# The residual x is added to finished output tiles on VectorE in two chosen slots, and no longer on GpSimd

## The chip, the cores and the metric

The kernel runs on one core of one Trainium2 chip. The metric is device time in microseconds (us) of one execution; lower is better. Three executions of the kernel before took 1524.72, 1524.98 and 1525.54 us, so its time is 1524.98 us (the median).

## What is computed

The layer works on x, 8 batches of 512 tokens with 512 features, all in float32. With xn the normalised rows of x, it computes `x + s * g`, where s is multi-head attention over xn (16 heads of 32 features) and g is SiLU of a mixture-of-experts block over xn (32 experts, 4 chosen for each token, limited capacity, and a shared expert):

```python
xn = _layernorm(x, axis=-1)
s = _L0_attn_ref(xn, L0_attn_Wqkv_w, L0_attn_Wqkv_b, L0_attn_out_w, L0_attn_out_b)
g = _silu(_L0_ffn_ref(xn, ...))
x = x + s * g
return x
```

The attention is the usual one:

```python
qkv = hidden_states @ Wqkv_w.T + Wqkv_b
q, k, v = (qkv[:, :, 0], qkv[:, :, 1], qkv[:, :, 2])
scores = jnp.einsum('bthd,bshd->bhts', q, k) * softmax_scale
attn = jax.nn.softmax(scores, axis=-1)
ctx = jnp.einsum('bhts,bshd->bthd', attn, v)
return ctx @ out_w.T + out_b
```

The change touches only the last addition, `x + ...`.

## The kernel before

The program has three stages: tokens (layer norm, router, shared expert), experts, and attention, which begins at about 610 us of the profiled span and which alone the change touches. Every float32 operand of a matmul is kept as a high part (rounded to the matmul's format) and a low part (the rest), so each product is three matmuls.

**Units, groups, slots.** The attention stage goes through 8 batches b; a batch has 4 groups j of 4 heads, and a head has 2 slots, each for half of the keys. So a group has slots s = 0 to 7, and a batch has 32 slots. In one slot, for the half unit at hand, the engines do this:

- TensorE: the scores `sc` (L1556); the weighted values `pv` of the half unit before (L1567); the scores `mx` for the maxima of the next group (L1545); then one piece of another product into one of two PSUM banks `aux`. In slots 0, 1, 2 and 7 that piece is x0, x1, x2, x3 (half a tile of the output projection, L1580, or of v, L1171); in 3 and 4 it is q, in 5 and 6 k of two groups later (L1161). Transposes of the maxima (L1534) come in slots 1 and 5.
- ScalarE: `probs` = exp of sc (L1288), in odd slots also the high part `p_hi` (L1294), parts of finished heads (L1301, L1304), high parts of q, k, v and the context, and once a batch SiLU of the tile `gate` (L1331).
- VectorE: in even slots the high part `p_hi` (L1391), in every slot the maxima `neg_max` (L1428), and in between `ctx_sum` (L1397), the norm of a finished group (L1403, slot 3), `ctx_lo` (L1407, slots 4 and 5 or so), low parts of q and k (L1144, slots 5 and 7), low parts of the maxima (`max_low`, L1423, slots 1 and 6), and for each half tile of output the two operations of `output` (L1414, L1418): bias is added in PSUM, then the product is multiplied into `gate`.
- GpSimd: the low part `p_lo` = probs - p_hi (L1505) in every slot, once a batch an accumulating DMA into `gate` (L1519), and the addition that the change moves (`result`, L1510).

**The residual.** `gate` holds the 4 tiles (512 features by 128 tokens each) of one batch of output. The halves of batch b - 1 are made in group j = 0 (slot 7) to j = 2 (slot 2). A tile is finished when its second half has been multiplied in, in slots 1 and 3 of groups 1 and 2. Behind its `p_lo` of these slots GpSimd waits for that (`aux_read`) and for the tile of x (`xin_loaded`; two buffers `xin`, loaded by SyncE), and adds x to the tile in place. The last batch is finished behind the loop.

**Who waits.** SyncE issues the loads and stores in a fixed order and waits in its queue. In group 1 the load of x for tile 2 stands behind the first addition (`y_done`), that for tile 3 behind the second. In group 2 the store of the whole of `gate` to the output (1 MB, L1259) waits for all four. Behind the store, in the same queue, stand two small DMAs (L1219) that copy the negative maxima into `q_stack`, for which `sc` of slot 0 of the next group waits; the same pair stands in group 1 with no store ahead of it. Buffers of probabilities are passed on by `phi_done`, `plo_done` and `pv_done`; the buffer mx is passed to TensorE by `mx_read`, which the maxima of the slot before set.

Of the kernel before, what the change touches and what calls it, by code (L numbers as in the profile page):

```python
# [10 lines left out]
ALU = mybir.AluOpType  # L11
# [6 lines left out]
B, S = 8, 512  # L18
# [947 lines left out]
def attention_stage(nc, keep, mem, ident, low, w_hi, w_lo, xT_hi, xT_lo, qk_bias, v_bias, o_bias, xT, x, acc_rows, out,  # L966
# [10 lines left out]
    def sb(name, shape, dt=F32):  # L977
        return mem.enter_context(nc.sbuf_tensor(name, shape, dt))
# [4 lines left out]
    def sem(name):  # L983
        return keep.enter_context(nc.semaphore(name))
# [9 lines left out]
    gate = sb("gate", [P, TT, D])  # L994
    stack = [[tile, sb(f"{a}_stack1", [K5, GH, S], F32R)] for a, tile in zip("qk", even)]
    xin = [sb("x_in0", [P, D]), xin1]
# [14 lines left out]
    aux_read = [sem(f"c_aux_read{i}") for i in range(2)]  # L1011
# [21 lines left out]
    xin_loaded = [sem(f"c_xin_loaded{i}") for i in range(2)]  # L1033
    gate_done = sem("c_gate_done")
    att_done = sem("c_att_done")
    y_done = sem("c_y_done")
# [18 lines left out]
    BANK = {"x0": 0, "max1": 0, "x1": 1, "x2": 0, "q": 1, "max0": 1, "k": 0, "x3": 1}  # L1055
# [8 lines left out]
    def product(j, n):  # L1064

        nth = 4 * j + n - 3
        if j == 0 and n < 3:
            return "v", 0, 1, n + 1
        if 0 <= nth < 2 * TT:
            return "out", -1, nth % 2, nth // 2  # L1070
        if j == 3 and n == 3:
            return "v", 1, 1, 0
        return "v", 1, 0, nth - 2 * TT

    def has(b, j, use):
        if not isinstance(b, int):
            return use[0] != "t"
        g = G * b + j
        if use[0] == "x":
            return 0 <= b + product(j, int(use[1]))[1] < B  # L1080
        if use[0] == "t":
            return g == G * B - 1
        return g + {"max1": 0, "max0": 1, "q": 2, "k": 2}[use] < G * B

    def earlier(b, j, use, bank=None):

        if not isinstance(b, int):
            per = 32 if bank is None else 16
            return per * b + (earlier(3, j, use, bank) - 3 * per)
        names = list(BANK)  # L1090
        count = sum(bank in (None, at) for at in PROLOGUE)
        for step in range(G * b + j + 1):
            for name in names if step < G * b + j else names[:names.index(use)]:
                count += has(step // G, step % G, name) and bank in (None, BANK[name])
        return count

    def made(b, j, use):

        return earlier(b, j, use) + 1

    def turn(b, j, use):

        return earlier(b, j, use, BANK[use])
# [5 lines left out]
    def opens(s, j):  # L1109

        return j == 0 and s in (5, 7)

    def before(b, j):
        return (b, j - 1) if j > 0 else (b - 1, G - 1)
# [271 lines left out]
    def vector(dve):  # L1386
# [23 lines left out]
        def output(b, half, tt, bank, ready):  # L1410
# [4 lines left out]
            if tt == 0 and half == 0:  # L1415
# [2 lines left out]
            dve.tensor_tensor(gate[:, tt, part], aux[bank][:, 0:W2], gate[:, tt, part], ALU.mult  # L1418
                              ).then_inc(aux_read[bank], 1)

        def max_low(pair, bank, g):
            dve.wait_ge(max_high_done, 2 * g + pair + 1)
            dve.tensor_tensor(neg_lo[pair][:], aux[bank][0:2 * TT, 0:P], neg_hi[pair][:].bitcast(F32),  # L1423
                              ALU.subtract).then_inc(aux_read[bank], 1)
# [18 lines left out]
        def step(b, j):  # L1443
            g = G * b + j
            first = isinstance(b, int) and g == 0

            def half_product(b2, j2, n):
                use = f"x{n}"
                if not has(b2, j2, use):
                    return  # L1450
                kind, ahead, half, at = product(j2, n)
                if kind == "v":
                    v_lo(dve, BANK[use], 2 * TT * (b2 + ahead) + TT * half + at, half, at)
                else:
                    output(b2 + ahead, half, at, BANK[use], made(b2, j2, use))

            for s in range(2 * GH):
                h, pair = divmod(s, 2)
                unit = GH * g + h
                if s == 6 and has(b, j, "max0"):  # L1460
                    max_low(0, BANK["max0"], g + 1)
                if s == 0 and j > 0:
                    half_product(*before(b, j), 3)
                if 0 < s < 4:
                    half_product(b, j, s - 1)
                if s == 5 and has(b, j, "q"):
                    qk_low(dve, 0, BANK["q"], g + 2, (j + 2) % G)
                if s == 7 and has(b, j, "k"):
                    qk_low(dve, 1, BANK["k"], g + 2, (j + 2) % G)
                if s == 3 and not first:  # L1470
                    normalise(g - 1, (j + 1) % 2)
                if s == 4 and j == 2:
                    ctx_low_part(g - 2, 0)
                if s == (5 if j == 2 else 4) and j != 1 and not first:
                    ctx_low_part(g - 1, (j - 1) % G)
                if pair == 0 or opens(s, j):
                    high_probs(unit, pair)
                if s == 0:
                    maxima(g, GH - 1, 1)
                elif follows(b, j, 1):  # L1480
                    maxima(g + 1, (s - 1) // 2, (s + 1) % 2)
                if s == 0 and j == 0 and not first:
                    half_product(*before(b, j), 3)
                if pair == 0 and (h >= 2 or not first):
                    head_out(unit - 2, g if h >= 2 else g - 1, (h - 2) % GH)
                if s == 1:
                    max_low(1, BANK["max1"], g)

        over_groups(dve, step)
        head_out(UNITS - 2, G * B - 1, 2)  # L1490
# [11 lines left out]
    def gpsimd(pool):  # L1502
        def low_probs(unit, pair):
            pool.wait_ge(phi_done[pair], unit + 1)
            pool.tensor_tensor(p_lo[pair][:], probs[pair][:], p_hi[pair][:].bitcast(F32), ALU.subtract  # L1505
                               ).then_inc(plo_done, 1)

        def result(b, tt):
            pool.wait_ge(xin_loaded[tt % 2], 16 * (2 * b + tt // 2 + 1))
            pool.tensor_tensor(gate[:, tt, :], gate[:, tt, :], xin[tt % 2][:], ALU.add).then_inc(y_done, 1)  # L1510

        def step(b, j):
            g = G * b + j
            for s in range(2 * GH):
                h, pair = divmod(s, 2)
                low_probs(GH * g + h, pair)
                if s == 2 and j == 3:
                    pool.wait_ge(acc_loaded, 16 * (b + 1))
                    pool.dma_start(gate[:], acc2_v[b], accum_op=ALU.add).then_inc(acc_added, 16)  # L1519
                if s in (1, 3) and j in (1, 2) and has(b, 1, "x0"):  # L1520
                    use = f"x{s - 1}"
                    pool.wait_ge(aux_read[BANK[use]], turn(b, j, use) + 1)
                    result(b - 1, product(j, s - 1)[3])

        over_groups(pool, step)
        for tt in range(TT):
            pool.wait_ge(last_gated, tt + 1)
            result(B - 1, tt)

    def tensor(pe):  # L1530
        def turn_maxima(g, pair, bank, free):
# [304 lines left out]
```

## Time and profile before

| | |
|---|---|
| time, median of 3 executions | 1524.98 us |
| the profiled execution, its own time | 1525.51 us |
| its span in the profile | 1523.8 us |
| TensorE matmuls busy | 1442.3 us, 95% of the span |
| VectorE busy | 1028.6 us, 68% |
| ScalarE busy | 936.2 us, 61% |
| GpSimd busy | 977.1 us, 64% |

The busy shares are means over three stages with different limits. In the attention stage one batch takes 109.9 us and looks like the next one, almost to the nanosecond, so one batch can be read for all; the batch whose groups 1 and 2 lie between 877 and 932 us is used below. In the timelines a row gives the start, the length and the instruction; the length of an instruction on VectorE or GpSimd includes time in which it has been issued and cannot go on. The start of an instruction can lie up to 0.1 us ahead of the end of the one before it.

### The profile page before, as it was taken

The numbers are of one execution on the slowest core, as the hardware profiler recorded it, in microseconds if no ns is written. First come the engines' busy times: TensorE is split into PE (matmuls) and PEld (weight loads), VectorE is DVE, ScalarE is ACT, GpSimd is POOL, SyncE is SP. The second block draws the span as 40 slices with busy tenths as digits, with TensorE's granted clock in tenths as the row PEclk, the third lists the DMA queues.
The fourth block names the chain that finished last, engine by engine and source line by source line (L and its number), as shares of the span: only waits on it lengthen the run. The fifth ranks groups of instructions, "written<-read, shape, count | busy, mean of one in ns | idle before, by whom it ended". The sixth has DMA issues, their size and how long they took to land.

```text
span 1523.8 us, 23337 instructions
## 1 busy us (share of the span) xinstructions
PE 1442.3 (95%) x7524; PEld 1158.6 (76%) x7524; DVE 1028.6 (68%) x1674; ACT 936.2 (61%) x1281; POOL 977.1 (64%) x590
## 2 busy tenths in 40 slices
PE   3999999998999999899999999999999999999986
PEld 2777777777888888766777777777778778778764
DVE  6776666532343222588788788888788887887784
ACT  3433333323555444377867877878778778778775
POOL 1444444444665764477688688687787687787775
PEclk9999999998999999999999999999999999999998
DMA  8244444627999996436446356346337347256243
GB/s 285 106 164 166 166 165 165 263 74 243 341 328 319 272 280 157 81 58 165 80 115 154 67 140 148 67 119 149 73 111 169 59 122 161 49 147 136 59 149 83
DMA packets 106365, 234.60 MB, mean 154 GB/s; under 512 B 19632, under 2 KB 20656, under 8 KB 101952
## 3 DMA queue, kind: packets, MB, share of 16 engines
q1 hardware_dynamic: 87344, 203.29, 45.2%
q0 software_dynamic: 18960, 30.52, 10.1%
q8 instruction: 35, 0.57, 0.2%
q14 instruction: 26, 0.21, 0.1%
HBM read 120.98 MB, written 61.97 MB: 120 GB/s over the span
## 4 chain that ended last, share of the span: by engine, by line
PE 78%; DVE 9%; issue 5%; ACT 3%; DMA 2%; POOL 1%; SPq 0%; DVEq 0%; POOLq 0%; ACTq 0%
PE pv L1567 11%; PE gu L617 11%; PE aux L1161 9%; PE gup L906 9%; PE mx L1545 6%; PE sc L1556 6%; PE yp L921 6%; PE aux L1171 6%; PE tp L647 5%; PE aux L1580 4%; DVE neg_max L1428 3%; PE tpe L894 2%; DVE p_hi L1391 2%; ACT probs L1288 2%; PE lgT L577 1%
## 5 line engine op out<-in xcount | busy, mean ns | idle before, releaser
L1505 POOL TENSOR_TENSOR p_lo<-probs,p_hi 128x1024 fp32r<-128x1024 f32 x256 | 619.6, 2421 | 215.0 <-DVE p_hi L1391 137.1
L1288 ACT ACTIVATE probs<-sc 128x1024 f32<-128x1024 f32 x256 | 262.1, 1024 | 112.9 <-PE sc L1556 107.9
L1428 DVE TENSOR_REDUCE neg_max<-mx 128x2 f32<-128x1024 f32 x256 | 311.3, 1216 | 11.1 <-PE mx L1545 9.2
L1567 PE MATMUL pv<-p_hi,v_cols 128*96 128x512 f32 x512 | 204.0, 398 | 4.4 <-POOL p_lo L1505 4.2
L1567 PE MATMUL pv<-p_lo,v_cols 128*96 128x512 f32 x512 | 202.6, 396 | 0.0
L1391 DVE CAST p_hi<-probs 128x1024 fp32r<-128x1024 f32 x144 | 131.3, 911 | 92.0 <-ACT probs L1288 85.1
L1545 PE MATMUL mx<-k_stack,q_stack 96*128 96x512 f32 x512 | 165.7, 405 | 16.4 <-DVE neg_max L1428 15.6
L1556 PE MATMUL sc<-q_stack,k_stack 98*128 98x512 f32 x512 | 166.4, 406 | 8.1 <-ACT probs L1288 6.2
L275 POOL DMA_INDIRECT slot_table<-entry,slot_no x128 | 127.8, 999 | 43.7 <-issue 43.7
L788 POOL DMA_INDIRECT acc_rows<-ys,tokens x64 | 94.8, 1482 | 89.4 <-ACT ys L852 65.1
L906 PEld LDWEIGHTS gup<-xt,raw_gu 128*128 128x128 f32 x1024 | 144.5, 198 | 5.6 <-issue 2.2
L906 PE MATMUL gup<-xt,raw_gu 128*128 128x160 f32 x1024 | 146.3, 301 | 1.8 <-ACT xt L817 1.8
L1545 PEld LDWEIGHTS mx<-k_stack,q_stack 96*128 96x128 f32 x512 | 93.3, 190 | 57.1 <-DVE neg_max L1428 29.1
L1294 ACT ACTIVATE p_hi<-probs 128x1024 fp32r<-128x1024 f32 x112 | 118.8, 1060 | 4.6 <-PE pv L1567 1.1
L1567 PEld LDWEIGHTS pv<-p_hi,v_cols 128*96 128x96 f32 x512 | 82.9, 162 | 39.2 <-POOL p_lo L1505 10.0
L1567 PEld LDWEIGHTS pv<-p_lo,v_cols 128*96 128x96 f32 x512 | 83.6, 163 | 35.7
L1556 PEld LDWEIGHTS sc<-q_stack,k_stack 98*128 98x128 f32 x512 | 85.9, 191 | 26.1 <-ACT probs L1288 9.4
L617 PE MATMUL gu<-xT_hi,sw_hi 128*128 128x512 f32 x256 | 103.6, 405 | 0.0
L617 PE MATMUL gu<-xT_lo,sw_hi 128*128 128x512 f32 x256 | 102.1, 399 | 0.0
L617 PE MATMUL gu<-xT_hi,sw_lo 128*128 128x512 f32 x256 | 102.1, 399 | 0.0
L1161 PE MATMUL aux<-xT_hi,w_hi 128*128 128x512 f32 x256 | 101.3, 396 | 0.4 <-DMA xT_lo<-xT 0.4
L1161 PE MATMUL aux<-xT_lo,w_hi 128*128 128x512 f32 x256 | 101.6, 397 | 0.0
(196 smaller groups left out, 3072.7 us busy)
## 6 DMA issues: line engine op xcount, KB each, us to landing
raw_gu<-in_W_gate_dram SPq DMA_DIRECT2D x32, 512.0 KB, 5.3
raw_gu<-in_W_up_dram SPq DMA_DIRECT2D x32, 512.0 KB, 8.2
raw_dn<-in_W_down_dram SPq DMA_DIRECT2D x32, 512.0 KB, 9.0
q_stack<-q_hi SPq DMA_DIRECT2D x128, 128.0 KB, 3.2
k_stack<-k_hi SPq DMA_DIRECT2D x128, 128.0 KB, 3.2
xT_hi<-xT SPq DMA_DIRECT2D x9, 1024.0 KB, 4.9
xT_lo<-xT SPq DMA_DIRECT2D x9, 1024.0 KB, 8.8
xin<-in_x_dram SPq DMA_DIRECT2D x8, 1024.0 KB, 8.3
```

The source lines that it names most:

```text
L275: pool.indirect_dma_start(out=table, out_offset=bass.IndirectOffsetOnAxis(ap=slot_no[:, j:j + 1], axis=0), in_=entry[:, t, k, :], in_offse ...
L617: last = pe.matmul(gu[mt % 2][:, j, :], w[:, k, at:at + P], xt[:, k, :], start=(k == 0 and q == 0), stop=(k == KT - 1 and q == 2))
L906: last = pe.matmul(gup[e % 2][:, it, j * CAP:(j + 1) * CAP], raw_gu[e % NW][:, j, k, at], xt[e % 2][:, k, :], start=(k == 0), stop=(k == K ...
L1161: last = pe.matmul(aux[bank][:], w[:, k, cols], xt[:, k, :], start=(k == 0 and q == 0), stop=(k == KT - 1 and q == 2))
L1288: act.activation(probs[pair][:], sc[:], ACT.Exp, scale=SCALE).then_inc(exp_done, 1)
L1294: act.activation(p_hi[pair][:], probs[pair][:], ACT.Copy).then_inc(phi_done[pair], 1)
L1391: dve.tensor_copy(p_hi[pair][:], probs[pair][:]).then_inc(phi_done[pair], 1)
L1428: dve.tensor_reduce(neg_max[h // 2][:, h % 2, 2 * tp:2 * tp + 2], mx[:], AX.X, ALU.max, negate=True).then_inc(mx_read, 1)
L1505: pool.tensor_tensor(p_lo[pair][:], probs[pair][:], p_hi[pair][:].bitcast(F32), ALU.subtract).then_inc(plo_done, 1)
L1545: last = pe.matmul(mx[:, n, :], stack[0][g2][0:K3, h, at], stack[1][g2][0:K3, h, :], start=True, stop=True)
L1556: last = pe.matmul(sc[:, n, :], stack[1][g2][:, h, at], stack[0][g2][:, h, :], start=True, stop=True)
L1567: last = pe.matmul(pv[h % 2][0:VW, :], v_cols[c // 2][:, 2 * pair + n, (c % 2) * 2 + h // 2, first:first + 3, :] .rearrange("p b d -> p (b ...
```

## The change

`result` moves from GpSimd's program to VectorE's. It stands at the end of slots 1 and 5 of groups 1 and 2 (behind the maxima, and in slot 1 behind `max_low`), not in slots 1 and 3. The tile, the buffer of x and the counters are the same; the four additions of the last batch, behind the loop, stay on GpSimd.

```diff
+        def result(b, j, use):
+
+            tt = product(j, int(use[1]))[3]
+            dve.wait_ge(xin_loaded[tt % 2], 16 * (2 * (b - 1) + tt // 2 + 1))
+            dve.wait_ge(aux_read[BANK[use]], turn(b, j, use) + 1)
+            dve.tensor_tensor(gate[:, tt, :], gate[:, tt, :], xin[tt % 2][:], ALU.add).then_inc(y_done, 1)
...
+                if s in (1, 5) and j in (1, 2) and has(b, 1, "x0"):
+                    result(b, j, "x0" if s == 1 else "x2")
...
-        def result(b, tt):
-            pool.wait_ge(xin_loaded[tt % 2], 16 * (2 * b + tt // 2 + 1))
+        def last_result(tt):
+            pool.wait_ge(xin_loaded[tt % 2], 16 * (2 * (B - 1) + tt // 2 + 1))
             pool.tensor_tensor(gate[:, tt, :], gate[:, tt, :], xin[tt % 2][:], ALU.add).then_inc(y_done, 1)
...
-                if s in (1, 3) and j in (1, 2) and has(b, 1, "x0"):
-                    use = f"x{s - 1}"
-                    pool.wait_ge(aux_read[BANK[use]], turn(b, j, use) + 1)
-                    result(b - 1, product(j, s - 1)[3])
```

The lines of what follows move: VectorE's maxima are L1435 in the changed kernel, `max_low` L1430, GpSimd's `p_lo` L1514, and the addition on VectorE L1426.

On VectorE, in group 2 inside the loop over batches, slots 1 and 2 read so before (ISA and REGISTER_ALU rows only compute the values to wait for):

```order
L1428 TENSOR_REDUCE neg_max<-mx 128x2 [waits c_mx_done]
L1422 ISA
L1423 TENSOR_TENSOR neg_lo<-aux,neg_hi 8x128 [waits c_max_high_done]
L1413 REGISTER_ALU
L1414 TENSOR_TENSOR aux<-aux,o_bias 128x256 [waits c_aux_done]
L1417 REGISTER_ALU
L1418 TENSOR_TENSOR gate<-aux,gate 128x256 [waits c_att_done]
```

and with the change:

```order
L1430 TENSOR_TENSOR neg_lo<-aux,neg_hi 8x128 [waits c_max_high_done]
L1424 ISA
L1425 ISA [waits c_xin_loaded0]
L1426 TENSOR_TENSOR gate<-gate,x_in 128x512 [waits c_aux_read0]
L1413 REGISTER_ALU
L1414 TENSOR_TENSOR aux<-aux,o_bias 128x256 [waits c_aux_done]
```

The addition now stands ahead of the two operations on x1, and so ahead of the `p_hi` of slot 2. In slot 5 of the same group it stands between the maxima and the `max_low` of slot 6:

```order
L1435 TENSOR_REDUCE neg_max<-mx 128x2 [waits c_mx_done]
L1425 REGISTER_ALU [waits c_xin_loaded1]
L1426 TENSOR_TENSOR gate<-gate,x_in 128x512 [waits c_aux_read0]
L1429 ISA
```

SyncE's queue is the same in both. In group 2 it reads:

```order
L1259 ISA [waits c_y_done]
L1259 DMA out_dram<-gate 128x4x512
L1217 REGISTER_ALU
L1219 DMA q_stack<-neg_hi 1x8x128 [waits c_aux_read1]
L1219 DMA q_stack<-neg_lo 1x8x128
```

What `y_done` waits for has moved from slot 3 of GpSimd to slot 5 of VectorE, and the two small DMAs stand behind it.

## Rows read from the trace of the kernel before

**Rows 1.** The page, part 1: busy us, share, instructions of each engine.

```profile
PE 1442.3 (95%) x7524; PEld 1158.6 (76%) x7524; DVE 1028.6 (68%) x1674; ACT 936.2 (61%) x1281; POOL 977.1 (64%) x590
```

**Rows 2.** Waits of TensorE, 745 to 1480 us: total, times, longest.

```profile
PE mx L1545 <- DVE neg_max L1428: 10.8, 15, 2.4
```

**Rows 3.** One line's durations, L1510 and L1403: ns min/median/max.

```profile
L1510 POOL TENSOR_TENSOR gate<-gate,x_in x32: 1260/1295/1755, 774.0 to 1520.1; 128x512 f32<-128x512 f32 x32
...
L1403 DVE TENSOR_TENSOR norm<-norm,ctx_sum x32: 681/803/2878, 670.4 to 1508.7; 128x512 f32<-128x512 f32 x32
```

**Rows 4.** Timeline of VectorE, third group of one batch (start, length, instruction).

```profile
909.04 0.27 DVE L1423 TENSOR_TENSOR neg_lo<-aux,neg_hi 8x128 fp32r<-8x128 f32 x1
909.64 0.43 DVE L1414 TENSOR_TENSOR aux<-aux,o_bias 128x256 f32<-128x256 f32 x1 [0.33 <-PE aux L1580]
...
911.34 1.55 DVE L1391 CAST p_hi<-probs 128x1024 fp32r<-128x1024 f32 x1 [0.81 <-ACT probs L1288]
...
915.58 0.68 DVE L1403 TENSOR_TENSOR norm<-norm,ctx_sum 128x512 f32<-128x512 f32 x1
...
917.31 1.76 DVE L1407 SCALAR_TENSOR_TENSOR ctx_lo<-norm,v_bias,ctx_hi 128x512 fp32r<-128x512 f32 x1
918.99 1.79 DVE L1391 CAST p_hi<-probs 128x1024 fp32r<-128x1024 f32 x1
920.70 1.21 DVE L1428 TENSOR_REDUCE neg_max<-mx 128x2 f32<-128x1024 f32 x1
...
923.75 1.20 DVE L1428 TENSOR_REDUCE neg_max<-mx 128x2 f32<-128x1024 f32 x1
```

**Rows 5.** Timeline of GpSimd, the same stretch.

```profile
908.68 2.39 POOL L1505 TENSOR_TENSOR p_lo<-probs,p_hi 128x1024 fp32r<-128x1024 f32 x1 [1.07 <-ACT p_hi L1294]
...
915.59 2.93 POOL L1505 TENSOR_TENSOR p_lo<-probs,p_hi 128x1024 fp32r<-128x1024 f32 x1 [0.22 <-ACT p_hi L1294]
918.49 1.75 POOL L1510 TENSOR_TENSOR gate<-gate,x_in 128x512 f32<-128x512 f32 x1
...
923.78 2.40 POOL L1505 TENSOR_TENSOR p_lo<-probs,p_hi 128x1024 fp32r<-128x1024 f32 x1 [0.55 <-ACT p_hi L1294]
```

**Rows 6.** Timeline of TensorE, the same stretch.

```profile
917.45 0.73 PE L1545 MATMUL mx<-k_stack,q_stack 96*128 96x512 f32 x2
...
921.97 0.73 PE L1545 MATMUL mx<-k_stack,q_stack 96*128 96x512 f32 x2 [1.01 <-DVE neg_max L1428]
...
930.55 0.63 PE L1556 MATMUL sc<-q_stack,k_stack 98*128 98x512 f32 x2
```

**Rows 7.** Timeline of VectorE, then of GpSimd, the same group of the last batch.

```profile
1465.23 2.88 DVE L1403 TENSOR_TENSOR norm<-norm,ctx_sum 128x512 f32<-128x512 f32 x1
...
1469.82 0.68 DVE L1391 CAST p_hi<-probs 128x1024 fp32r<-128x1024 f32 x1
...
1465.17 2.39 POOL L1505 TENSOR_TENSOR p_lo<-probs,p_hi 128x1024 fp32r<-128x1024 f32 x1 [0.16 <-ACT p_hi L1294]
```

**Rows 8.** Waits of TensorE, 1460 to 1472 us.

```profile
PE mx L1545 <- DVE neg_max L1428: 2.4, 1, 2.4
PE sc L1556 <- DMA q_stack<-neg_lo: 0.8, 1, 0.8
```

**Rows 9.** Timeline of SyncE's queue, then the store's tile: issue to landing.

```profile
925.32 0.43 SPq L1259 DMA_DIRECT2D out_dram<-gate  x1
...
DMA to landing us min/median/max: 4.6/4.6/4.6
```

**Rows 10.** Timeline of VectorE, then of GpSimd, second group of that batch.

```profile
888.45 0.68 DVE L1403 TENSOR_TENSOR norm<-norm,ctx_sum 128x512 f32<-128x512 f32 x1
...
894.65 1.23 DVE L1428 TENSOR_REDUCE neg_max<-mx 128x2 f32<-128x1024 f32 x1 [0.25 <-PE mx L1545]
...
888.93 2.46 POOL L1505 TENSOR_TENSOR p_lo<-probs,p_hi 128x1024 fp32r<-128x1024 f32 x1 [0.70 <-ACT p_hi L1294]
...
895.70 2.39 POOL L1505 TENSOR_TENSOR p_lo<-probs,p_hi 128x1024 fp32r<-128x1024 f32 x1 [0.23 <-ACT p_hi L1294]
```

More of the change, by code:

```diff
@@ L1527, in gpsimd @@
             pool.wait_ge(last_gated, tt + 1)
-            result(B - 1, tt)
+            last_result(tt)
     def tensor(pe):
```

## Prediction

> **What bounds the kernel now.** The reader starts with the busy times [rows 1]: TensorE 95%, every other engine under 70%. So a change that gives work from one helper to another pays or costs only through TensorE's waits. The second view lists these for the steady part of the attention stage [rows 2]: 15 waits for the maxima, 10.8 us in 735 us. Most of it is one wait of 1.01 us in each of six batches [rows 6]. That is all a change like this could give back. The third step is the timeline around that wait. At 918.99 the cast to `p_hi` of slot 4 takes 1.79 us, where the same cast takes 0.68 us elsewhere [rows 4, 7], and GpSimd's addition to `gate` runs from 918.49 to 920.24 [rows 5]. The maxima behind the cast start at 920.70 and TensorE's next `mx` has to wait for them. So the two engines hinder each other, and the addition that the change moves is a cause of the wait.
>
> The hindrance goes both ways, and that decides my forecast. VectorE's norm (L1403, both inputs in SBUF, 512 columns, the very form of the moved addition) takes 0.681 us at best and 2.878 at worst [rows 3]. The worst is in the last batch: the norm starts at 1465.23, 0.06 us behind a `p_lo` of GpSimd that holds from 1465.17 to 1467.56, and ends at 1468.11, 0.55 us after it [rows 7]. TensorE waits 2.4 us there [rows 8]. In the batch I read, norm and `p_lo` start at 915.58 and 915.59: the norm is first and takes 0.68, the `p_lo` takes 2.93 for its usual 2.39 [rows 4, 5]. The operation that comes first goes on, the other stands for all of it. Here the margin is a hundredth of a microsecond.
>
> **The change, part by part.** There are 7 batches with 4 moved additions, 28 in all.
>
> (a) Removed from GpSimd: 28 x 1.295 us = 36 us of its time [rows 3]. GpSimd is 64% busy and TensorE does not wait for it in the steady part, so of itself this is worth nothing. Worth something is that slot 4's cast is no longer held by the addition of slot 3: 1.79 - 0.68 = 1.1 us earlier, up to the 1.01 us wait, in six batches. Alone: -6 us.
>
> (b) Added on VectorE: 28 x 0.68 = 19 us, on an engine that is 68% busy over the span. The cover is its idle time before the casts (0.81 us at 911.34) [rows 4]. That would nearly hide 0.68, if the addition could start at once.
>
> (c) The addition of slot 1, group 2. `max_low` ends at 909.04 + 0.27 = 909.31, in the middle of a `p_lo` that holds until 908.68 + 2.39 = 911.07 [rows 4, 5]. As the norm did, the addition should end 0.55 us later, at 911.62. The two operations on x1, 0.43 us each [rows 4], follow, the cast then starts at about 912.4 and ends at 913.05. Before it ended at 911.34 + 1.55 = 912.89: it gained nothing from the freed GpSimd and is 0.15 to 0.2 us later. Everything up to the norm on VectorE is back to back, so the norm comes to 915.75. The `p_lo` of slot 3 is released by ScalarE, whose order does not change, at 915.59 [rows 5]. The norm now loses: it goes on at 915.59 + 2.39 = 917.98 and ends at 918.53. The maxima behind it end at 919.7, and TensorE's `mx`, which started at 917.45 [rows 6], starts at 919.7: 2.2 us late. From there VectorE needs `ctx_lo` (0.73, since GpSimd is idle then), the cast (0.68) and the maxima (1.21), to 922.1. TensorE itself needs the same 4.5 us from one `mx` to the next less the old 1.01 wait, so it comes to its next `mx` at 919.7 + 3.5 = 923.2 and finds the maxima done. Before, that `mx` started at 921.97. Net 1.2 us late per batch, the old wait included.
>
> (d) The addition of slot 5, group 2. The maxima that stood at 923.75 start at about 924.3 now, the addition at 925.5. The `p_lo` of slot 5 was at 923.78 [rows 5]; ScalarE waits for `ctx_lo`, which is 1.25 us later (920.3 for 919.07), so that `p_lo` comes to about 925.0. It is first again, by 0.4 us, and the addition ends at 925.0 + 2.39 + 0.55 = 927.95. Only then may SyncE store the 1 MB of `gate`, before issued at 925.32, and the two small DMAs with the maxima stand behind it. Between that issue and the `sc` that needs them lay 930.55 - 925.32 = 5.2 us, and the store takes 4.6 us to land [rows 9, 6]. Now the store is issued at 928.0 and lands at 932.6 at the earliest, while `sc` would be ready at 930.55 + 1.2 = 931.75. The wait lies between 0.85 (the small ones land with the store) and 1.45 us (they need the whole old distance). The trace has one wait of this kind, 0.8 us [rows 8]. I take 1.0.
>
> (e) Group 1. The same blocking delays its cast of slot 2 by 0.2 to 0.3 us, but here the norm led by 888.93 - 888.45 = 0.48 us [rows 10] and should keep 0.2. The addition of slot 5 comes at 895.9, behind a `p_lo` at 895.70, and ends at 898.65 [rows 10]; no store stands in SyncE's queue, and I cost it at nothing, the cover being the slack of the small DMAs. From below it is 0, from above 1 us a batch.
>
> (f) The last of the seven has the norm blocked already and little work on TensorE; its addition of slot 5 and the store behind it cost. Nearest is (d): 1 to 3 us, I take 2.
>
> The sum, against the profiled execution of 1525.5 us: 6 x (1.2 + 1.0) + 2.0 = 15.2, which gives 1540.7. The median of the runs is 0.5 below that execution: 1540.2, I say 1540.
>
> A rule speaks for the change. By the Trainium skill, GPSIMD Engine Reference, section 4.1 (Engine selection), an elementwise add belongs on VectorE, GpSimd being about 2x slower for two inputs. The durations agree (1.295 for 0.681 us). By the rule alone only (a) and (b) count, and the sum is about 1519 to 1520. The same skill has a rule against it, SBUF — State Buffer, section "Who interferes with whom": a VectorE instruction with two SBUF inputs contends with a GpSimd one that reads SBUF, and issue order decides who blocks. The one 2.88 us norm agrees, and by it the sum is the one above.
>
> **The rivals.**
>
> Rival 1, the other side: faster. Slot 4's cast is freed, the norm stays first, and the addition of slot 5 gets ahead of its `p_lo` or costs the store nothing. It needs the lateness in (c) under 0.01 us, or a `p_lo` of slot 3 that slips with it. Price: -6 x 1.0, so 1519. For it: six waits are there and their cause goes. Against: rows 7 and the hundredth in rows 4 and 5.
>
> Rival 2, one of two. Either the norm loses, but the store is in time (6 x 1.2 + 1 = 8.2, 1533), or the norm stays first and the store is late (TensorE 0.75 us early per batch, then a wait of 1.9: 6 x 1.2 + 2 = 9, 1534). The margin of 0.4 us in (d) is thin enough for the first.
>
> Rival 3, group 1 too. If the 0.2 us left in (e) are not there, its norm is blocked as well: TensorE has about 0.4 us of slack there, so about 2.0 of the 2.4 us count, 6 x 2.0 = 12 on top: 1552.
>
> Rival 4, nothing: VectorE takes the addition in its idle time and the old waits only change their names: 1525.
>
> **How the numbers follow.** Both as in (c) and (d): 0.44, 1540. Rival 2: 0.27. Rival 3: 0.08. Rival 4: 0.08. Rival 1: 0.13. Slower by over 0.2% (3 us, about what a measurement of this kernel can tell from no change) holds 0.44 + 0.27 + 0.08 = 0.79. The range goes from 1522, where rival 4 begins, to 1549, which takes in the upper prices of (d), (e) and (f) (6 x 0.45 + 1, and 5 of the 6 of group 1); it leaves out rival 1 and most of rival 3, 0.2 in all.
>
> **What the profile after would show.** Additions L1426 on VectorE of 2.3 to 2.9 us, not 0.68, in slot 1 and slot 5 (right: (c), (d)). Norms of 2.8 us in group 2 of every batch, with a wait of TensorE for the maxima of over 2 us each (right: (c); short norms mean rival 1 or 2). Waits of `sc` for `q_stack<-neg_lo` of about 1 us, six times or seven (right: (d)). The 1.01 us wait gone (right: (a)). Norms of 2.8 us in group 1 as well: rival 3. The forecast is wrong if an operation with two SBUF inputs does not stand behind a running `p_lo`, or if the additions of VectorE come ahead of it.

## The result, and the profile after

The changed kernel takes 1547.14 us (median of 4 executions, 1543.57 to 1547.41) beside 1524.95 us of the kernel before (4 executions): 22.2 us slower, ratio 1.014 with a 95% interval of 1.0122 to 1.0157. The forecast was 1540 with a range of 1522 to 1549: the direction is right and the time is inside the range, 7 us above the point. The profiled execution took 1546.96 us, its span is 1545.1 us.

The page's busy times of the changed kernel, to be read against [rows 1]:

```profile
PE 1453.4 (94%) x7524; PEld 1162.5 (75%) x7524; DVE 1078.1 (70%) x1702; ACT 936.9 (61%) x1281; POOL 935.7 (61%) x562
```

GpSimd has lost 41 us (not 36: half of its additions had taken 1.75 us and not the median of 1.295) and VectorE has gained 50, not 19. The rows of the two lines on VectorE say where the rest is (ns min/median/max, first and last start, forms):

```profile
L1426 DVE TENSOR_TENSOR gate<-gate,x_in x28: 2123/2394/2858, 773.9 to 1492.1; 128x512 f32<-128x512 f32 x28
...
L1403 DVE TENSOR_TENSOR norm<-norm,ctx_sum x32: 681/809/2803, 672.0 to 1530.0; 128x512 f32<-128x512 f32 x32
```

Not one of the 28 additions takes the 0.68 us of its work; the best takes 2.12. The norm's median is still 0.81, but seven of the 32, those of group 2, now take 2.6 to 2.8 us. TensorE's waits in the attention stage (total, times, longest), against [rows 2]; the window ends at 1500 us here, since the last batch comes later:

```profile
PE mx L1550 <- DVE neg_max L1435: 12.7, 14, 2.0
PE sc L1561 <- DMA q_stack<-neg_lo: 8.1, 10, 1.9
PE sc L1561 <- ACT probs L1288: 6.5, 8, 0.9
PE aux L1539 <- DVE gate L1418: 3.5, 7, 0.5
```

The first two rows are the change: the longest wait for the maxima of each batch is no longer 1.01 us but 1.2 to 2.0, and the waits for `q_stack<-neg_lo` are ten where there was one [rows 8]: eight of 0.4 to 0.7 (six behind the store, two at slot 4 of group 2) and two of 1.8 and 1.95 in the last batch. The two lower rows are in the trace of before as well and do not differ by more than 0.3 us.

Now the same group of the same batch that was read before. VectorE (start, length, instruction), against [rows 4]:

```profile
913.11 2.39 DVE L1426 TENSOR_TENSOR gate<-gate,x_in 128x512 f32<-128x512 f32 x1
...
916.22 0.69 DVE L1391 CAST p_hi<-probs 128x1024 fp32r<-128x1024 f32 x1
...
919.60 2.77 DVE L1403 TENSOR_TENSOR norm<-norm,ctx_sum 128x512 f32<-128x512 f32 x1
922.29 1.21 DVE L1435 TENSOR_REDUCE neg_max<-mx 128x2 f32<-128x1024 f32 x1
923.42 0.74 DVE L1407 SCALAR_TENSOR_TENSOR ctx_lo<-norm,v_bias,ctx_hi 128x512 fp32r<-128x512 f32 x1
924.08 0.68 DVE L1391 CAST p_hi<-probs 128x1024 fp32r<-128x1024 f32 x1
...
929.28 2.54 DVE L1426 TENSOR_TENSOR gate<-gate,x_in 128x512 f32<-128x512 f32 x1
931.75 0.27 DVE L1430 TENSOR_TENSOR neg_lo<-aux,neg_hi 8x128 fp32r<-8x128 f32 x1
```

GpSimd, against [rows 5]:

```profile
912.56 2.40 POOL L1514 TENSOR_TENSOR p_lo<-probs,p_hi 128x1024 fp32r<-128x1024 f32 x1 [1.11 <-ACT p_hi L1294]
916.98 4.84 POOL L1514 TENSOR_TENSOR p_lo<-probs,p_hi 128x1024 fp32r<-128x1024 f32 x2 [2.03 <-DVE p_hi L1391]
...
928.88 2.40 POOL L1514 TENSOR_TENSOR p_lo<-probs,p_hi 128x1024 fp32r<-128x1024 f32 x1 [1.63 <-ACT p_hi L1294]
```

The addition of slot 1 (913.11) stands behind the `p_lo` that began at 912.56, and ends at 915.50, 0.54 us behind it; the cast of slot 2 follows at 916.22. The row at 916.98 is two `p_lo` back to back, the second from 919.43; the norm starts at 919.60, 0.17 us too late, and ends at 922.37. The addition of slot 5 (929.28) stands behind the `p_lo` of 928.88 and ends at 931.82, 0.54 us behind that one. The cast of slot 4 (924.08) takes 0.68 us and no longer 1.79. TensorE, against [rows 6]:

```profile
918.09 0.73 PE L1550 MATMUL mx<-k_stack,q_stack 96*128 96x512 f32 x2
...
923.56 0.73 PE L1550 MATMUL mx<-k_stack,q_stack 96*128 96x512 f32 x2 [1.60 <-DVE neg_max L1435]
...
926.91 0.63 PE L1550 MATMUL mx<-k_stack,q_stack 96*128 96x512 f32 x2
...
936.63 0.72 PE L1561 MATMUL sc<-q_stack,k_stack 98*128 98x512 f32 x2 [0.67 <-DMA q_stack<-neg_lo]
```

SyncE's queue, and the store's time from issue to landing, against [rows 9]:

```profile
932.03 0.43 SPq L1259 DMA_DIRECT2D out_dram<-gate  x1
932.59 0.71 SPq L1219 DMA_DIRECT2D q_stack<-neg_hi  x1
933.36 1.37 SPq L1219 DMA_DIRECT2D q_stack<-neg_lo  x1
...
DMA to landing us min/median/max: 4.2/4.2/4.2
```

The first `mx` above is that of slot 3. That of slot 4 waits 1.60 us for the maxima behind the norm; that of slot 5, which used to wait 1.01, follows with no wait. The wait is shorter than the lateness: counted from the first `sc` of the group (906.39 here, 902.51 before) the `mx` of slot 4 starts 2.2 us later than before, because slot 3 is already longer. The store of `gate` could only be issued at 932.03, when the addition had ended; the small DMAs follow it, the last at 933.36, and the `sc` that needs them waits and starts at 936.63.

What it costs is best seen in slots. I take the time from one `sc` to the next in TensorE's timeline; group 2 of the batch read (us, slots 0 to 7):

| | 0 | 1 | 2 | 3 | 4 | 5 | 6 | 7 | group |
|---|---|---|---|---|---|---|---|---|---|
| before | 3.30 | 3.62 | 3.28 | 3.30 | 3.37 | 4.55 | 3.33 | 3.29 | 28.04 |
| after | 3.30 | 3.59 | 3.28 | 3.75 | 5.21 | 3.27 | 3.33 | 4.51 | 30.24 |

Slots 3 to 5 together are 1.0 us longer, slot 7 is 1.2 longer, and 0.1 each comes in groups 1 and 3. A whole batch, by the same measure, went from 109.93 to 112.33 us. The experiments are told in this measure, which is free of what lies ahead of the stage. Slot 3 differs from batch to batch (3.75 to 4.12 us, part of it a wait for the small DMAs at the `sc` of slot 4), but slots 3 and 4 together take 8.92 to 8.96 in the four steady batches at full clock: what TensorE loses at slot 3 it waits less for the maxima of slot 4.

### The profile page after: what moved, and what is told of

The parts are those of the page before. It is cut to its first block, busy times and chain, and to the rows that moved or that the text cites. A ratio compares the mean times of both kernels' runs of the same rounds, so it can differ in the third digit from the quotient of the medians.

```text
span 1545.1 us, 23325 instructions
## 1 busy us (share of the span) xinstructions
PE 1453.4 (94%) x7524; PEld 1162.5 (75%) x7524; DVE 1078.1 (70%) x1702; ACT 936.9 (61%) x1281; POOL 935.7 (61%) x562
## 4 chain that ended last, share of the span: by engine, by line
PE 74%; DVE 10%; issue 6%; ACT 4%; DMA 3%; SPq 1%; POOL 1%; DVEq 0%; POOLq 0%; ACTq 0%
PE pv L1572 10%; PE gu L617 10%; PE gup L906 9%; PE aux L1161 9%; PE sc L1561 6%; PE mx L1550 6%; PE yp L921 6%; PE tp L647 5%; PE aux L1171 5%; PE aux L1585 4%; DVE neg_max L1435 3%; DMA q_stack<-neg_lo 2%; PE tpe L894 2%; ACT probs L1288 2%; DVE gate L1426 1%
## 5 line engine op out<-in xcount | busy, mean ns | idle before, releaser
L1514 POOL TENSOR_TENSOR p_lo<-probs,p_hi 128x1024 fp32r<-128x1024 f32 x256 | 617.5, 2414 | 278.4 <-DVE p_hi L1391 197.1
L1435 DVE TENSOR_REDUCE neg_max<-mx 128x2 f32<-128x1024 f32 x256 | 311.2, 1216 | 12.0 <-PE mx L1550 10.8
L1391 DVE CAST p_hi<-probs 128x1024 fp32r<-128x1024 f32 x144 | 113.1, 786 | 72.2 <-ACT probs L1288 64.7
```

The costliest lines, as they stand in the source:

```text
L1391: dve.tensor_copy(p_hi[pair][:], probs[pair][:]).then_inc(phi_done[pair], 1)
L1435: dve.tensor_reduce(neg_max[h // 2][:, h % 2, 2 * tp:2 * tp + 2], mx[:], AX.X, ALU.max, negate=True).then_inc(mx_read, 1)
```

## Experiments

Twelve kernels were run on three chips, each chip with the kernel before beside them: it took 1525.74 us on the first (runs 1 to 4), 1525.90 on the second (5 to 8), 1526.00 on the third (9 to 12). Ratios are against those, and times of different chips are compared only roughly. "Batch" is the length of a steady batch as above; before it is 109.93 us, with the change 112.33.

**1. `one_input`: the same place and time on VectorE, one input.** Is it the time on VectorE, or what GpSimd is running meanwhile? The addition of x to these 28 tiles is left out; in its place VectorE reads the tile of x with the same count of columns.

```diff
-            dve.tensor_tensor(gate[:, tt, :], gate[:, tt, :], xin[tt % 2][:], ALU.add).then_inc(y_done, 1)
+            dve.tensor_reduce(spare[:], xin[tt % 2][:], AX.X, ALU.max).then_inc(y_done, 1)
```

> In place of each of the 28 moved additions VectorE does a reduction over the same x tile (128x512, one SBUF input, a result nobody reads), in the same slots with the same waits and the same signal; so the residual x is left out of 7 of the 8 batches. Port theory (an operation with two SBUF inputs stands behind a running p_lo): the 28 operations take about 0.7 us each and never 2.4; all norms of group 2 stay at 0.68; the 1.01 us wait at slot 5 goes; time 1519 to 1522. Rival, work: VectorE simply lacks 0.7 us of room in these slots; then the norm in group 2 is still late and blocked, and the time stays at 1540 or more.

Measured: 1518.87 us, ratio 0.9956 (0.9940 to 0.9973), batch 108.83. The new line and the norm's, then TensorE's waits from 745 to 1480 us:

```profile
L1427 DVE TENSOR_REDUCE spare<-x_in x28: 662/667/678, 774.2 to 1467.9; 128x1 f32<-128x512 f32 x28
...
L1404 DVE TENSOR_TENSOR norm<-norm,ctx_sum x32: 679/805/2211, 672.0 to 1502.0; 128x512 f32<-128x512 f32 x32
```

```profile
PE mx L1551 <- DVE neg_max L1436: 2.9, 8, 1.0
PE sc L1562 <- DMA q_stack<-neg_lo: 2.0, 2, 1.1
```

None of the 28 is held: 662 to 678 ns each. No norm of group 2 is held either, and the 1.01 us wait is gone (slot 5 takes 3.28 us for 4.55). So 19 us more work on VectorE cost next to nothing (slot 7 of group 2 takes 3.53 us for 3.29, since its maxima come a little late), and a batch is 1.1 us shorter than before. That is term (a) less this 0.25, and nearly the whole loss of the change is in how its additions stand to GpSimd's `p_lo`.

Two things keep this run from showing that the count of inputs is what matters. It is another instruction, with a result of one column and not 512. And other instructions are still held in it, as they are in the kernel before, such as this `ctx_lo`, which takes 0.74 us elsewhere and here ends 0.56 us behind the `p_lo`:

```profile
917.08 2.10 DVE L1408 SCALAR_TENSOR_TENSOR ctx_lo<-norm,v_bias,ctx_hi 128x512 fp32r<-128x512 f32 x1
...
916.23 2.39 POOL L1515 TENSOR_TENSOR p_lo<-probs,p_hi 128x1024 fp32r<-128x1024 f32 x1 [1.09 <-ACT p_hi L1295]
```

Casts to `p_hi`, with one SBUF input, are held too: 1.79 us at 918.99 in the kernel before. `behind_cast` below tests the addition itself.

**2 and 3. `s1_only`, `s5_only`: one half of the change each.** The other half goes back to GpSimd's slots 3 and 1; a wait on `y_done` keeps the four additions in their order.

```diff
-                if s in (1, 5) and j in (1, 2) and has(b, 1, "x0"):
-                    result(b, j, "x0" if s == 1 else "x2")
+                if s == 1 and j in (1, 2) and has(b, 1, "x0"):
+                    result(b, j, "x0")
```

> Only the additions of slot 1 are on VectorE; those of x2 are back on GpSimd in slot 3. Theory: group 2 keeps its blocked norm (2.8 us) and TensorE loses 0.45 + 1.84 - 1.28, about 1.0 us per batch, as in the changed kernel; the store is in time, so no waits of sc for q_stack<-neg_lo of 0.6 us: 1532 to 1536. Rival, the store is most of the loss: 1526 or less.

Measured: 1538.24 us, ratio 1.0091 (1.0072 to 1.0110), above the expected range. The additions of slot 1 take 2.13 to 2.40 us, the seven norms are held, and no `sc` waits behind the store, all as expected. The batches are of two lengths, 110.93 and 112.5; the long ones (four of the five from the third to the seventh) all have a stretch in which TensorE's granted clock is 0.5, told of in the last section. Without these 4 x 1.5 us the time would have been about 1532, at the edge of the range.

```diff
-                if s in (1, 5) and j in (1, 2) and has(b, 1, "x0"):
-                    result(b, j, "x0" if s == 1 else "x2")
+                if s == 5 and j in (1, 2) and has(b, 1, "x0"):
+                    result(b, j, "x2")
```

> Only the additions of slot 5 are on VectorE; those of x0 are back on GpSimd in slot 1. Theory: the norm of group 2 is first again (0.68 us), the cast of slot 4 is freed (TensorE gains 1.0 us per batch), but the addition of slot 5 is blocked (2.4 to 2.6 us) and the store late, so sc of the next group waits for q_stack<-neg_lo 1.5 to 2 us per batch: 1530 to 1535. Rival, the slot 5 addition is harmless: 1519 to 1521.

Measured: 1538.13 us, ratio 1.0075 (1.0054 to 1.0097). It missed: I had expected short norms and 1530 to 1535 us. The norms of group 2 were long in four of the seven batches, though nothing of slot 1 had been added. The norm and GpSimd's `p_lo` in one of them:

```profile
1028.21 2.91 DVE L1403 TENSOR_TENSOR norm<-norm,ctx_sum 128x512 f32<-128x512 f32 x1
...
1028.19 2.39 POOL L1516 TENSOR_TENSOR p_lo<-probs,p_hi 128x1024 fp32r<-128x1024 f32 x1 [0.19 <-ACT p_hi L1294]
```

With a lead of a hundredth of a microsecond before, any shift of the two is enough; here the norm comes 0.02 us late and pays 2.2 us for it. So this kernel as a whole did not isolate slot 5, and the two halves had to be separated in another way (runs 4 to 12). One steady batch with a short norm does show it: 111.02 us, 1.1 over the kernel before, with slot 7 at 5.19.

**4. `store_behind`: the change, with the store issued behind the two small DMAs.**

```diff
             if j == 2 and outs:
...
-            if has(b, j, "max0"):
-                stack_max(0, BANK["max0"], turn(b, j, "max0") + 1, (j + 1) % 2)
```

(The last two lines go ahead of the first.)

> The changed kernel, with SyncE's 1 MB store of group 2 issued behind the two small DMAs of the maxima, not ahead of them. Theory: the waits of sc for q_stack<-neg_lo at the start of group 3 (0.39 to 0.67 us, slot 7 of group 2 4.51 for 3.29) go, 1.2 us per batch and about 2 us in the last: 1537 to 1540, with the norms of group 2 still 2.8 us. Rival: the small DMAs are late because VectorE's max_low is late, not because of the store; then the time stays within 2 us of 1547.

Measured: 1536.70 us, ratio 1.0077 (1.0061 to 1.0094), batch 111.41. Slot 7 falls from 4.51 to 3.69 us, the norms stay at 2.8. The place of the store in the queue is worth 0.9 us a batch and not the 1.2 expected. No `sc` of a steady batch's group 3 waits for `q_stack<-neg_lo` any more; the 0.4 that slot 7 keeps over its old 3.29 is a wait for the maxima, which stand behind the held addition of slot 5 (`mx` starts 1.69 us behind the `sc` of its slot, 1.39 before).

**5. `norm_first`: the change, with the norm ahead of the two operations on the output in slot 3.** It then has a lead over its `p_lo` again.

```diff
+                if s == 3 and not first:
+                    normalise(g - 1, (j + 1) % 2)
...
-                if s == 3 and not first:
-                    normalise(g - 1, (j + 1) % 2)
```

(From behind the half products of the slot to ahead of them.)

> The changed kernel, with VectorE's norm of slot 3 (L1403) put ahead of the two operations on x2 of the same slot, so about 0.8 us earlier, in all groups. Nothing else. Theory: the norm of group 2 is first again (0.68 us, p_lo 2.9), slot 4 is about 3.3 us and not 5.2; the store stays late: 1530 to 1535. Rival, VectorE has too much work in group 2: under 3 us gained on 1547.

Measured: 1535.40 us (median of three executions; a fourth, at 2762.92 us, is left out), ratio 1.0057 (1.0037 to 1.0078), just above the expected range, batch 111.27. TensorE's waits:

```profile
PE sc L1561 <- DMA q_stack<-neg_lo: 6.4, 9, 1.4
...
PE mx L1550 <- DVE neg_max L1435: 4.7, 18, 0.4
```

The longest wait for the maxima is 0.4 us, and the waits behind the store stand. The edit gives back 1.06 us a batch: group 2 is 1.44 shorter, but slot 4 of group 1 takes 3.65 us for 3.25. The norm is not free in its new place: it takes 1.07 us in every group, because it now starts before the `p_lo` of slot 2 has ended.

**6. `norm_store`: both edits of 4 and 5.** If norm and store were all, what is left is (a), and the kernel must be faster than before.

> The changed kernel with both edits: the norm of slot 3 first, and the store behind the small DMAs. Theory (the two waits are the whole loss, and the freed cast of slot 4 is gained): 1518 to 1523. Rival, each takes the other's place or the additions of slot 5 cost something besides: 1526 or more.

Measured: 1529.11 us, ratio 1.0022 (1.0012 to 1.0031), batch 110.40. My theory missed and the rival held: with both edits the change still costs 110.40 - 108.83 = 1.57 us a batch more than `one_input`. Its waits:

```profile
PE mx L1550 <- DVE neg_max L1435: 4.2, 16, 0.4
...
PE sc L1561 <- DMA q_stack<-neg_lo: 2.5, 5, 1.2
```

And a norm of group 2 with the `p_lo` of slots 2 and 3 (two back to back, the first to 918.49):

```profile
917.98 1.07 DVE L1403 TENSOR_TENSOR norm<-norm,ctx_sum 128x512 f32<-128x512 f32 x1
...
916.10 5.20 POOL L1514 TENSOR_TENSOR p_lo<-probs,p_hi 128x1024 fp32r<-128x1024 f32 x2 [2.03 <-DVE p_hi L1391]
```

Sixteen short waits for the maxima where `one_input` has eight. By slots of one batch: slot 3 of group 2 takes 3.83 us and not 3.25, slot 4 3.60 and not 3.25, slot 7 3.78 and not 3.53, slot 4 of group 1 3.66 and not 3.27; these four are the 1.57. A part at slot 3 and 4 and in group 1 is the norm, which is still held for 0.39 us, now behind the `p_lo` of slot 2 (see also run 9).

**7. `behind_cast`: the additions directly behind the casts to `p_hi` of slots 2 and 4.** GpSimd's `p_lo` of an even slot waits for exactly that cast, so at the cast's end GpSimd is not running anything.

```diff
+                if s in (2, 4) and j in (1, 2) and has(b, 1, "x0"):
+                    result(b, j, "x0" if s == 2 else "x2")
...
-                if s in (1, 5) and j in (1, 2) and has(b, 1, "x0"):
-                    result(b, j, "x0" if s == 1 else "x2")
```

> The changed kernel with the additions of VectorE moved to slots 2 and 4, directly behind the cast to p_hi, where GpSimd is idle because it waits for that cast. Theory: each addition gets the port first and takes 0.68 us, the p_lo behind it starts 0.6 us later with slack to spare, the norm of group 2 stays first, the store is in time: 1519 to 1524. Rival: the delay of p_lo or of the maxima by 0.6 us reaches TensorE: 1526 to 1532.

Measured: 1520.39 us (1518.86 to 1521.96), ratio 0.9962 (0.9950 to 0.9975), batch 109.23. The additions:

```profile
L1426 DVE TENSOR_TENSOR gate<-gate,x_in x28: 677/682/685, 775.2 to 1464.6; 128x512 f32<-128x512 f32 x28
```

All 28 take their 0.68 us, with both inputs in SBUF, and the norms of group 2 are short. The work is the same as in the change, the engine is the same, and the time is some 27 us less. The `p_lo` that meets the addition pays instead, 2.79 us for 2.40. Against `one_input` a batch is 0.4 us longer: 0.7 more at slot 5 (3.98 us, a wait for the maxima) and 0.25 less at slot 7.

**8. `g1_only`: the change in group 1 alone,** group 2 as before.

```diff
-                if s in (1, 5) and j in (1, 2) and has(b, 1, "x0"):
+                if s in (1, 5) and j == 1 and has(b, 1, "x0"):
```

> The additions of group 1 are on VectorE in slots 1 and 5, those of group 2 on GpSimd in slots 1 and 3 as before. Theory: group 1 costs 0.1 us per batch, 1525 to 1527, unless the small shift tips the tie of norm and p_lo in group 2 (0.01 us): then its norm is 2.8 us and the time 1531 to 1534. Rival (both groups cost alike): half of the loss, 1536.

Measured: 1526.45 us, ratio 1.0005 (0.9996 to 1.0015). In group 1 the norms keep their lead, as (e) said. Of the batches some take 109.99 us and three take 111.00; in those the norm of group 2 lost by two hundredths:

```profile
1025.30 2.92 DVE L1403 TENSOR_TENSOR norm<-norm,ctx_sum 128x512 f32<-128x512 f32 x1
...
1025.28 2.40 POOL L1516 TENSOR_TENSOR p_lo<-probs,p_hi 128x1024 fp32r<-128x1024 f32 x1 [0.20 <-ACT p_hi L1294]
```

**9. `cast_norm`: `behind_cast` with the norm first,** the edits of 7 and 5 together.

> Additions directly behind the casts of slots 2 and 4 (as in behind_cast), and the norm of slot 3 ahead of the operations on x2. Theory: with the norm 0.8 us earlier the p_lo of slot 3 is not held by it, ctx_lo of group 2 stands less behind that p_lo, and the wait of TensorE at slot 5 of group 2 (0.45 us left in behind_cast) shrinks: 1517 to 1520. Rival, in group 1 the earlier norm delays something by 0.4 us as slot 4 of group 1 did in norm_first (3.63 for 3.27): 1520 to 1523.

Measured: 1519.47 us (1517.76 to 1520.22), ratio 0.9957 (0.9944 to 0.9971), batch 109.13. Slot 5 falls from 3.98 to 3.42 us, but slot 4 rises to 3.53 and slot 4 of group 1 to 3.49: a norm at the head of slot 3 costs some 0.25 us in groups 1 and 2 (it takes 0.85 us there). Both readings were partly right, and the kernel is level with `behind_cast`.

**10 and 11. `x0_cast`, `x2_cast`: one addition in the place of the change, the other behind its cast.** With run 7 and the change these make a square of two choices, free of the tie that spoiled run 3.

```diff
+                if s == 2 and j in (1, 2) and has(b, 1, "x0"):
+                    result(b, j, "x0")
...
-                if s in (1, 5) and j in (1, 2) and has(b, 1, "x0"):
-                    result(b, j, "x0" if s == 1 else "x2")
+                if s == 5 and j in (1, 2) and has(b, 1, "x0"):
+                    result(b, j, "x2")
```

> x0's addition directly behind the cast of slot 2, x2's addition in slot 5 as in the change. Theory: the norm of group 2 stays first or loses only by the tie; the whole price is that of the slot 5 addition, 0.9 us per batch for the store, about 0.4 for the maxima behind it, less the freed cast: 1527 to 1532 with short norms, 1533 to 1538 where the tie falls. Rival, slot 5 is harmless without slot 1: 1521.

Measured: 1533.36 us, ratio 1.0046 (1.0031 to 1.0062), batch 110.78. Norms are short, and the time is 1.4 us above the range expected for that; the waits are those behind the addition of slot 5, for the store and for the maxima:

```profile
PE sc L1563 <- DMA q_stack<-neg_lo: 7.3, 10, 2.5
...
PE mx L1552 <- DVE neg_max L1435: 5.7, 13, 0.8
```

> x0's addition in slot 1 as in the change, x2's addition directly behind the cast of slot 4. Theory: every norm of group 2 is blocked (2.8 us), no wait of sc for q_stack<-neg_lo in group 3: about 1.0 to 1.7 us per batch above before, 1532 to 1537. Rival, slot 1 is harmless without slot 5: 1521.

(The edit is the mirror image: x2 behind the cast of slot 4, x0 in slot 1.)

Measured: 1541.85 us, ratio 1.0099 (1.0084 to 1.0115), batch 112.48, above the expected range. All norms of group 2 are held, no `sc` waits behind the store from batch to batch; each of the six batches between the first and the last has the stretch at granted clock 0.5.

```profile
PE mx L1552 <- DVE neg_max L1435: 13.5, 13, 2.0
```

**12. `after_again`: the changed kernel once more, unedited.**

> The changed kernel once more, beside the others. Expected: 1543 to 1548, with a different count of the short stretches of TensorE at half clock in the seven groups 2 (the profiled execution had 2 in the loop); each such stretch is expected to add 0.9 to 1.5 us to its batch, and batches without one to last 112.3 us.

Measured: 1546.02 us, ratio 1.0128 (1.0112 to 1.0143). Batches of 112.3 us, and two (the second, 113.1, and the sixth, 113.6) with a granted clock of 0.5 for a stretch; in the first profile it was the sixth and the seventh.

The square of runs 7, 10, 11 and the change, us per steady batch:

| | x2 behind cast 4 | x2 in slot 5 |
|---|---|---|
| x0 behind cast 2 | 109.23 | 110.78 |
| x0 in slot 1 | 112.48 (clock at 0.5 once) | 112.33 |

The addition in slot 5 costs 1.55 us, the one in slot 1 another 1.55 on top. Together they are the 3.1 us between `behind_cast` and the change. The cell at 112.48 can't be read as it stands: less the 1.5 us that the clock cost in `s1_only`, the addition in slot 1 alone would cost some 1.7 (an estimate).

## Why the prediction was right, and where a size was off

**(a), the freed cast: right.** Predicted 1.0 us a batch. `one_input` has it with (b): 109.93 - 108.83 = 1.1, and the cast at 924.08 takes 0.68.

**(b), the work itself is nearly free: right,** by the same run, in which it costs 0.25 us a batch at slot 7. The page's own sum of busy time on VectorE would mislead: 50 us more, of which some 19 are work.

**(c), the addition of slot 1 and the norm: right, in mechanism and in net.** Predicted: the addition ends 0.55 us behind the `p_lo`, the norm loses by 0.16, net +1.2 us. Measured: 0.54, 0.17, and +1.0 in slots 3 to 5. The `mx` of slot 4 comes 2.2 us late, as forecast; the sign named for it, a wait of over 2 us, did not come (1.2 to 2.0), since part of the lateness arises at slot 3. That the engines block each other rests on `behind_cast`, where the very same instruction at another moment takes 0.68 us, and on the ends of the held ones, 0.54 to 0.56 us behind the `p_lo` each time; `one_input` shows that VectorE's time is not the cause. The Trainium skill's page SBUF — State Buffer, section "Who interferes with whom", says of this pair that the one issued first goes on and the other waits; all 28 additions and seven norms here agree. The Trainium skill's page GPSIMD Engine Reference, section 4.1, which would place an elementwise addition on VectorE, gave 1519 to 1520 as the sum: that is the time of `behind_cast` (1520.39), and 27 us off for the place where this change puts it.

**(d), the store: right, with a part left out.** Predicted +1.0 a batch, all of it behind the store; slot 7 is 1.2 longer. `store_behind` gives 0.92 back, so the store's part was well sized; the rest is a wait for the maxima behind the held addition, which the step did not have. The waits of `sc` themselves are 0.4 to 0.7 us, not the 1 us named as a sign. The addition was to end 2.94 us behind the start of its `p_lo`, and does.

**(e), group 1: right.** The norms there kept their lead. I costed it at nothing; it is 0.1 us, with 0.1 more in group 3 (slots 7 and 0 around the group borders): some 1 us over the program, within the bound of 0 to 1 a batch.

**(f), the last batch: the size.** Predicted 2, measured 3.7 (103.55 to 107.26). Group 2 is 2.35 us longer: `sc` waits 1.95 us for `q_stack<-neg_lo` at slot 4 (0.8 before) and 1.79 behind the store, and only the wait of 2.4 for the maxima is gone; 1.3 more come in group 3, whose first `sc` is this one, at half the clock:

```profile
1499.00 1.22 PE L1561 MATMUL sc<-q_stack,k_stack 98*128 98x512 f32 x2 [1.79 <-DMA q_stack<-neg_lo]
```

**What failed is no step of the mechanism but sizes.** The sum said 15.2 us, the spans differ by 21.3. The batches from the second to the seventh account for 16.1 (13.2 predicted): 0.2 a batch in groups 1 and 3, and 0.9 us in each of two batches in which the clock fell. The last batch gives 3.7 for 2. And 1.7 us lie ahead of the attention stage, where no instruction was changed: its first `sc` starts at 634.7 us before and at 636.4 after, and between 633.4 and 636.8 in all the kernels here; in `after_again`, the same kernel, it starts at 635.0. So that is scatter and no effect of the change; without it the loss is 19.6 us. A clock that falls was in no term of the sum.

**And one thing was right for an incomplete reason.** My working had the additions cost through the norm and through the store, and nothing besides. The net of (c) came out, but it holds a part that I had not separated: `norm_store` has both repairs and a batch is still 1.6 us over `one_input`. An addition that is held for 2.4 us also holds VectorE, so the maxima and casts behind it come late; where the norm is held as well, its wait hides that (argued from the slots; no run has this lateness alone). The single repairs (1.06 and 0.92) thus sum to 2.0 of the 3.5 us between `one_input` and the change, and only moving the additions gets the rest. Had someone used my step (c) to forecast `norm_store`, as I did, it would have said faster than before, and it is slower.

What stays open: how much of those 1.6 us is due to the norm's new place in `norm_store` (run 9 has 0.25 to 0.3 at each of two slots for it, beside short additions and with a norm of 0.85 us; in `norm_store` it takes 1.07), and what makes TensorE's clock fall in one batch and not in the next.

## What to carry to other kernels

An operation that moves to an idle engine takes its reads of SBUF with it: before pricing it by its own duration, look at what the neighbour is running at the moment it would start, and put it where the neighbour is waiting for this very engine (here directly behind the cast; same work, 27 us less, and faster than either kernel). Where two engines start within a few hundredths of a microsecond of each other and the order decides over 2 us, treat the order as a coin, and give one of them a real lead. And an item in a queue hands the lateness of what it waits for to everything behind it: before moving the producer of a large store, look at what stands behind the store.

## What the runs showed of the hardware that was not expected

**TensorE's clock fell for a few microseconds after a wait.** Busy time by stretch, the granted clock in the column PEclk; two stretches that begin with a long wait of the changed kernel, and the same place in a batch whose wait was 1.58 us:

```profile
core 0: us, PE busy (x) PEld busy (x) DVE busy (x) ACT busy (x) POOL busy (x), PEclk, DMA share, GB/s
1258.60:1264.60 6.00, 4.11 (x13) 3.10 (x14) 5.61 (x8) 3.46 (x6) 2.53 (x2) 0.79 0.00 0
1371.80:1377.80 6.00, 4.08 (x12) 3.12 (x13) 5.12 (x7) 2.92 (x6) 2.56 (x2) 0.75 0.00 0
1034.00:1040.00 6.00, 4.42 (x20) 3.26 (x19) 5.67 (x8) 3.88 (x6) 2.57 (x2) 1.00 0.00 0
```

And TensorE's timeline in the first of them (start, length, instruction):

```profile
1260.49 0.73 PE L1550 MATMUL mx<-k_stack,q_stack 96*128 96x512 f32 x2 [1.92 <-DVE neg_max L1435]
1261.06 0.40 PE L1161 MATMUL aux<-xT_hi,w_hi 128*128 128x512 f32 x1
1261.30 0.40 PE L1161 MATMUL aux<-xT_hi,w_lo 128*128 128x512 f32 x1
...
1263.56 0.63 PE L1572 MATMUL pv<-p_hi,v_cols 128*96 128x512 f32 x1
1263.99 0.63 PE L1572 MATMUL pv<-p_lo,v_cols 128*96 128x512 f32 x1
1264.42 0.63 PE L1572 MATMUL pv<-p_hi,v_cols 128*96 128x512 f32 x1
...
1265.86 0.39 PE L1161 MATMUL aux<-xT_hi,w_hi 128*128 128x512 f32 x1
1266.10 0.40 PE L1161 MATMUL aux<-xT_hi,w_lo 128*128 128x512 f32 x1
```

After the wait of 1.92 us the matmuls start 0.24 us apart; from 1262.1 to 1265.5 the granted clock is 0.5, the 1.2 GHz level, and they start 0.43 us apart; then 0.24 again. A stretch costs 0.9 us here and some 1.5 in `s1_only` (112.5 for 110.93). In the steady batches each one begins within 1.7 us of the end of a wait of TensorE for the maxima: 1.92 and 1.96 us in the changed kernel, 1.28 and 1.35 in `after_again`, 1.90 in `s5_only`, 1.99 in `s1_only`, 1.66 to 1.99 in `x2_cast`; in the last batch of the changed kernel it is a wait for `q_stack<-neg_lo` (1.95 and 1.79). In kernels whose waits in these batches stay at 1.01 us or less (before, `one_input`, `behind_cast`, `cast_norm`, `norm_first`, `norm_store`, `x0_cast`) there is none; the kernel before has its first of this stage in the last batch, where the clock falls at 1468.4, within the 2.4 us wait of [rows 8]. That speaks for a long wait as a condition, but its length does not decide: waits of 1.88 and 1.90 in `after_again`, 1.79 in `g1_only`, 1.99 in `s1_only` and six of 0.4 to 1.7 in `store_behind` passed without a fall. No run changed the wait's length alone, and the cause stays open. So a wait that grows can cost more than its own length.

**The second of the two engines pays more than the overlap.** VectorE's operation with two SBUF inputs ends 0.54 us behind the `p_lo` that held it, in every case read (0.54 to 0.56), which is most of the 0.68 that it takes alone. The casts to `p_hi` and the `ctx_lo` that are held end 0.55 to 0.56 behind as well, in the kernel before and in `one_input` too. When GpSimd comes second the price is smaller, since it only waits for 0.68 us of VectorE: 2.93 for 2.40 [rows 5].
